# Moving a layer's expert quads from one row into three, and re-ordering the steps of two static schedules

**Profile.** The page is one execution under the profiler, slowest core; times in us unless marked ns, Lnnn a source line. Parts: engine busy times, 40 slices in busy tenths (PEclk is TensorE's granted clock), DMA queues, the critical chain, the costliest instruction groups (busy, mean ns, idle before and its releaser), DMA issues. The chain is left out here.

```text
span 2306.8 us, 41492 instructions
## 1 busy us (share of the span) xinstructions
PE 1673.7 (73%) x14712; PEld 969.8 (42%) x14712; DVE 1443.0 (63%) x2712; ACT 1051.7 (46%) x2312; POOL 934.1 (40%) x1022
## 2 busy tenths in 40 slices
PE   2737877768898997776777775713689997766883
PEld 2613433435566664433343443411234446654331
DVE  4477776666685676686697784424976653323673
ACT  3314345435555555445545546320345653334653
POOL 2103676661323224444545536430047721114565
PEclk9558888988999999988988977755678989987776
DMA  9712132225555562324424323325012237774333
GB/s 258 221 43 64 53 93 75 88 68 170 160 175 155 156 183 83 104 78 125 125 73 137 108 76 96 99 83 189 22 47 82 74 104 236 230 209 133 97 100 91
DMA packets 259654, 274.57 MB, mean 119 GB/s; under 512 B 29452, under 2 KB 221116, under 8 KB 256284
## 3 DMA queue, kind: packets, MB, share of 16 engines
q1 hardware_dynamic: 194896, 199.22, 29.5%
q0 software_dynamic: 21984, 51.94, 7.6%
q10 hardware_dynamic: 42572, 20.76, 3.2%
HBM read 163.88 MB, written 105.58 MB: 117 GB/s over the span
## 5 line engine op out<-in xcount | busy, mean ns | idle before, releaser
L1110 DVE TENSOR_REDUCE row_max_first<-bank_first 128x1 f32<-128x512 f32 (+3 forms) x704 | 400.7, 631 | 111.2 <-PE bank_first L615 109.1
L826 ACT ACTIVATE probs_first<-bank_first 128x512 f32<-128x512 f32 x640 | 334.8, 608 | 132.8 <-PE bank_first L666 74.4
L610 PE MATMUL bank_first<-k_first,q_first 64*128 64x128 bf16 (+3 forms) x1024 | 147.1, 341 | 153.4 <-DVE row_max_first L1110 83.5
L1981 DVE TENSOR_REDUCE row_max_second<-bank_second 128x1 f32<-128x512 f32 (+3 forms) x352 | 201.9, 633 | 62.0 <-PE bank_second L1705 58.8
L1849 ACT ACTIVATE probs_second<-bank_second 128x512 f32<-128x512 f32 x320 | 170.9, 601 | 87.1 <-PE bank_second L1756 84.4
L1915 POOL DMA_INDIRECT expert_in<-normed_second,slot_id_second x128 | 123.6, 966 | 175.7 <-DVE expert_id_second L2069 134.2
L638 PE MATMUL bank_first<-q_first,k_first 64*128 64x512 bf16 (+3 forms) x1024 | 134.8, 328 | 69.5 <-DMA q_first<-max_first 26.1
L694 PE MATMUL out_first<-probs_first,v_first 128*32 128x512 f32 (+3 forms) x2048 | 180.5, 500 | 4.3 <-ACT probs_first L826 4.2
L1931 POOL DMA_INDIRECT late_second<-expert_out,slot_id_second x128 | 125.9, 984 | 67.4 <-issue 38.1
L968 POOL DMA_INDIRECT expert_in<-normed_first,slot_id_first x128 | 128.5, 1004 | 40.3 <-issue 40.0
L1027 POOL DMA_INDIRECT late_first<-expert_out,slot_id_first x128 | 126.3, 987 | 40.1 <-issue 39.5
(11 more groups left out here) (296 smaller groups left out, 3699.6 us busy)
## 6 DMA issues: line engine op xcount, KB each, us to landing
normed_second<-in_moe_w SPq DMA_DIRECT2D x144, 192.0 KB, 2.8
normed_first<-in_moe_w SPq DMA_DIRECT2D x136, 192.0 KB, 2.8
qk_first<-parts_first SPq DMA_DIRECT2D x32, 384.0 KB
q_first<-qk_first SPq DMA_DIRECT2D x96, 128.0 KB
k_first<-qk_first SPq DMA_DIRECT2D x96, 128.0 KB
expert_in<-zeros_first ACTq DMA_DIRECT2D x16, 640.0 KB, 3.9
normed_second<-expert_in SPq DMA_DIRECT2D x36, 256.0 KB, 3.4
expert_out<-late_second POOLq DMA_DIRECT2D x36, 256.0 KB, 3.7
```

The source lines that it names most:

```text
L610: pe.matmul(dst[half][:, c, 0:(i + 1) * P], q[rows, j0 + c, i * P:(i + 1) * P], k[rows, j0 + c, 0:(i + 1) * P], start=(c == 0), stop=False)
L826: act.activation(probs[:, (5 * g + u) % UNITS, half, :], back[use].tile[:], ACT.Exp).then_inc(back[use].taken, 1)
L1110: dve.tensor_reduce(row_max[:, i, h0:h0 + heads], src[:, :, 0:(i + 1) * P], AX.X, ALU.max)\
L1981: dve.tensor_reduce(row_max[:, i, h0:h0 + heads], src[:, :, 0:(i + 1) * P], AX.X, ALU.max)\
```

**Starting point.**

| | us |
| --- | --- |
| median of three | 2306.88 |
| profiled execution, its own time | 2308.68 |
| span of its trace | 2306.8 |
| PE busy | 1673.7 (73%) |
| DVE busy | 1443.0 (63%) |
| ACT busy | 1051.7 (46%) |
| POOL busy | 934.1 (40%) |
| DMA packets moved | 274.57 MB, mean 119 GB/s |
| mean granted clock of TensorE | 0.824 of full speed |

**Reference program.**

```python
xn = layernorm(x)
s = rwkv(xn)                                    # time mix, r/k/v projections, scan over the 512 tokens, sigmoid(r) * y @ Wo
g = silu(dense(xn) + moe8(xn))                  # dense: 16 heads, causal attention, rmsnorm, gated ffn of 512
                                                # moe8: top 2 of 8 experts, silu(x@e1) * (x@e3) @ e2, rmsnorm
x = x + s * g
xn = layernorm(x)
s = attention8(xn)                              # 8 heads, q and k of 3 dims plus a direction term, causal, @ Wo
g = silu(moe16(xn))                             # top 2 of 16 experts with a capacity; silu(gate) * up @ down
x = x + s * g
```

**Modification.**

`EXTRAS2` goes from (2, 10, 11) to (2, 9, 12): the second layer's scatter has rows 2 to 8 (before 2 to 9), its quads are laid beside rows 9, 10 and 11 (before beside row 10 alone), and the combine starts at row 12 (before 11). The lists `SLOT`, `SLOT2` and `COMBINE` have their entries in another order. In `SLOT` the row's `max_rows` and `max_load` go from the end of the slot before to the start of its own, `mix` 1 and the load `xr` to the slot before, `max_split` stays near the end. In `SLOT2` `max_split` and `max_rows` go to the start of the row's own slot, and the last two `exp` of a row into the slot behind. `COMBINE` gets more `rest`. No step is added or taken out.

```diff
--- before.py
+++ after.py
@@ -92,23 +92,25 @@
 
 
 COMBINE = [
-    ("rest", 0), ("gather", 0), ("rest", 0), ("rest", 0), ("znorm", 1), ("rest", 0), ("zT", 1), ("rest", 0), ("combine1", 0),
-    ("rest", 0), ("combine2", 0), ("rest", 0), ("zlogits", 1), ("combine3", 0), ("combine4", 0), ("zstat", 0), ("rest", 0),
+    ("rest", 0), ("rest", 0), ("rest", 0), ("gather", 0), ("rest", 0), ("znorm", 1), ("rest", 0), ("zT", 1), ("rest", 0),
+    ("rest", 0), ("combine1", 0), ("rest", 0), ("combine2", 0), ("rest", 0), ("rest", 0), ("zlogits", 1), ("combine3", 0),
+    ("rest", 0), ("combine4", 0), ("zstat", 0), ("rest", 0), ("rest", 0),
 ]
 LEAD = 0
 EXTRAS = (1, 5, 9)
 SLOT = [
-    ("rkvr", 0, 0), ("xnT", 2), ("exp", -1, 3, 4), ("stacks", 1), ("mix", 0, 1), ("mix", 0, 2), ("exp", 0, 0, 0),
-    ("exp", 0, 0, 1), ("state1", 0), ("values", -1, 3), ("exp", 0, 0, 2), ("state2", 0), ("qk", 2), ("split1", 2),
-    ("exp", 0, 0, 3), ("v", 0), ("rkvr", 0, 1), ("max", 1, 0), ("state3", 0), ("rkvr", 0, 2), ("state4", 0), ("exp", 0, 0, 4),
-    ("exp", 0, 1, 0), ("exp", 0, 1, 1), ("state5", 0), ("exp", 0, 1, 2), ("values", 0, 0), ("exp", 0, 1, 3), ("exp", 0, 1, 4),
-    ("max", 1, 1), ("exp", 0, 2, 0), ("max", 1, 2), ("max", 1, 3), ("values", 0, 1), ("exp", 0, 2, 1), ("max", 1, 4),
-    ("turn", -1, 1), ("split2", 2), ("max", 1, 5), ("max", 1, 6), ("split3", 2), ("attnT", -1), ("exp", 0, 2, 2), ("xr", 0),
-    ("exp", 0, 2, 3), ("keep", 2), ("max", 1, 7), ("max", 1, 8), ("s", 0), ("max", 1, 9), ("max", 1, 10), ("max", 1, 11),
-    ("oproj", -1), ("max", 1, 12), ("mix", 1, 0), ("max", 1, 13), ("max", 1, 14), ("exp", 0, 2, 4), ("h", -1), ("max", 1, 15),
-    ("max", 1, 16), ("max", 1, 17), ("max", 1, 18), ("hT", -1), ("max", 1, 19), ("ffn", -1, 0), ("max", 1, 20), ("ffn", -1, 1),
-    ("max", 1, 21), ("ffn", -1, 2), ("ffn", -1, 3), ("exp", 0, 3, 0), ("exp", 0, 3, 1), ("max_split", 1), ("ffn_down", -1),
-    ("turn", 0, 0), ("max_rows", 1), ("exp", 0, 3, 2), ("max_load", 1), ("values", 0, 2), ("pre", -1), ("exp", 0, 3, 3),
+    ("rkvr", 0, 0), ("max_rows", 0), ("max_load", 0), ("exp", -1, 3, 4), ("xnT", 2), ("rkvr", 0, 1), ("state1", 0),
+    ("mix", 0, 2), ("state2", 0), ("stacks", 1), ("v", 0), ("values", -1, 3), ("exp", 0, 0, 0), ("exp", 0, 0, 1), ("qk", 2),
+    ("exp", 0, 0, 2), ("split1", 2), ("state3", 0), ("state4", 0), ("rkvr", 0, 2), ("exp", 0, 0, 3), ("exp", 0, 0, 4),
+    ("exp", 0, 1, 0), ("exp", 0, 1, 1), ("split2", 2), ("state5", 0), ("exp", 0, 1, 2), ("values", 0, 0), ("exp", 0, 1, 3),
+    ("max", 1, 0), ("exp", 0, 1, 4), ("s", 0), ("max", 1, 1), ("exp", 0, 2, 0), ("max", 1, 2), ("exp", 0, 2, 1), ("max", 1, 3),
+    ("split3", 2), ("turn", -1, 1), ("max", 1, 4), ("max", 1, 5), ("values", 0, 1), ("exp", 0, 2, 2), ("max", 1, 6),
+    ("max", 1, 7), ("attnT", -1), ("max", 1, 8), ("exp", 0, 2, 3), ("max", 1, 9), ("max", 1, 10), ("max", 1, 11),
+    ("oproj", -1), ("max", 1, 12), ("xr", 1), ("exp", 0, 2, 4), ("max", 1, 13), ("max", 1, 14), ("h", -1), ("mix", 1, 0),
+    ("max", 1, 15), ("max", 1, 16), ("values", 0, 2), ("max", 1, 17), ("mix", 1, 1), ("hT", -1), ("max", 1, 18),
+    ("max", 1, 19), ("ffn", -1, 0), ("ffn", -1, 1), ("ffn", -1, 2), ("max", 1, 20), ("ffn", -1, 3), ("max", 1, 21),
+    ("exp", 0, 3, 0), ("max_split", 1), ("ffn_down", -1), ("exp", 0, 3, 1), ("turn", 0, 0), ("keep", 2), ("pre", -1),
+    ("exp", 0, 3, 2), ("exp", 0, 3, 3),
 ]
 
 
@@ -1340,13 +1342,13 @@
                     sp.sem_clear(signal)
 
 
-EXTRAS2 = (2, 10, 11)
+EXTRAS2 = (2, 9, 12)
 SLOT2 = [
-    ("qk", 2), ("max_load", 0), ("split1", 2), ("split2", 2), ("split3", 2), ("values", -1, 1), ("v", 0), ("turn", -1, 0),
-    ("exp", 0, 0, 0), ("max", 1, 0), ("exp", 0, 0, 1), ("max", 1, 1), ("exp", 0, 0, 2), ("max", 1, 2), ("exp", 0, 0, 3),
-    ("max", 1, 3), ("exp", 0, 0, 4), ("max", 1, 4), ("max", 1, 5), ("max", 1, 6), ("values", 0, 0), ("max", 1, 7),
-    ("exp", 0, 1, 0), ("max", 1, 8), ("turn", -1, 1), ("stacks", 2), ("max", 1, 9), ("exp", 0, 1, 1), ("max", 1, 10),
-    ("max_split", 1), ("exp", 0, 1, 2), ("attnT", -1), ("exp", 0, 1, 3), ("exp", 0, 1, 4), ("s", -1), ("max_rows", 1),
+    ("max_split", 0), ("exp", -1, 1, 3), ("qk", 2), ("split1", 2), ("exp", -1, 1, 4), ("max_rows", 0), ("max_load", 0),
+    ("turn", -1, 0), ("split2", 2), ("split3", 2), ("max", 1, 0), ("values", -1, 1), ("v", 0), ("max", 1, 1), ("exp", 0, 0, 0),
+    ("exp", 0, 0, 1), ("exp", 0, 0, 2), ("max", 1, 2), ("exp", 0, 0, 3), ("exp", 0, 0, 4), ("exp", 0, 1, 0), ("max", 1, 3),
+    ("exp", 0, 1, 1), ("max", 1, 4), ("exp", 0, 1, 2), ("max", 1, 5), ("turn", -1, 1), ("values", 0, 0), ("stacks", 2),
+    ("max", 1, 6), ("max", 1, 7), ("max", 1, 8), ("attnT", -1), ("max", 1, 9), ("max", 1, 10), ("s", -1),
 ]
```

**Effect.** New time over old: 0.9767, so faster.

The changed kernel takes 2254.87 us (median of four, 2253.57 to 2258.17) against 2310.26 us for the kernel before in the same comparison: a ratio of 0.9767, 95% interval 0.9741 to 0.9792, 2.3% or some 55 us less (against 2306.88, the median that the prediction had, it is 52). The profiled execution took 2258.17 us, its span 2256.3 us.

A forecast was written before the change was run, and what follows sets the result against it. The prediction took the static step order to decide which engine waits, with GpSimd's gathers holding the second layer's last part. Some 20 us less in each layer, from 2306.88 us, gave 2265 us, range 2215 to 2305.

The forecast's parts named there:

- first term: First layer: mixes put farther ahead of their projections cut TensorE's waits for GpSimd, a quarter of some 80 us, 20 us.
- The caution in the same sentence: First layer: VectorE's maxima end other waits (28.2 us), so only a quarter of the mixes' some 80 us was counted.
- Second term: Second layer: quads beside rows 9 to 11 fill idle TensorE and stretch the gathers less, net some 20 us less.
- the step that failed: Second layer's quads: row 9 goes in almost free, row 11 lengthens the stretch by some 10 to 15 us.
- The strongest other side: All 32 rows: delayed maxima or state steps add 1 us each, no gain in either layer, 2339 us; chance of slower 0.11.

**Why the prediction was right in its time, and where its sum was not.**

The prediction was 2265 us with a range of 2215 to 2305; the kernel took 2254.87 us. The forecast of 42 us less was in the main two terms of 20 us, one for each layer. By the runs with one layer's change alone, the first layer gave 37.7 us (2269.06 against 2306.78) and the second 15.9 us (2290.86 against 2306.77). That the sum came within 11 us is partly luck: the first term was half of what it measured, for another reason than the one given, and the second came from the new order of the row's steps, which the forecast did not count.

**The main cause.** Two thirds of the gain is the new order of the first layer's recurrence against its attention. With only those entries moved (GpSimd's mixes, the projections of r, k and v, the five state steps and the output projection `s`) the kernel took 2270.39 against 2306.78 us, 36.4 us less, and the rest of the first layer's lists added nothing that the noise lets one tell. Within them, two things are needed together. The mixes alone cost 6.7 us (2313.42 us); the projections and state steps alone cost 42 us (2348.77 us), with TensorE waiting 102 us for mixes; both give 36 us.

**What the mechanism is.** Each engine works through its own list in order. The Trainium skill's page "PSUM — Partial Sum Buffer", under "Engine vs sequencer instructions", calls the queues of ScalarE, VectorE and GpSimd strictly first in, first out, and has matmuls start in program order; the traces agree: in the kernel before VectorE stood idle 6.07 us before the maxima of the next row's first unit, with the state steps of the current row behind them in its list.

```profile
379.77 1.29 DVE L1110 TENSOR_REDUCE row_max_first<-bank_first 128x1 f32<-128x512 f32 x2 [6.07 <-PE bank_first L615]
380.98 1.27 DVE L1225 TENSOR_TENSOR_SCAN q_all_first<-expo_first 128x512 f32<-128x512 f32 x1
...
388.51 3.35 DVE L1237 RECIPROCAL k_rel_first<-er_first 128x512 f32<-128x512 f32 x1
...
392.62 3.68 DVE L1110 TENSOR_REDUCE row_max_first<-bank_first 128x1 f32<-128x512 f32 x6
```

It then ran its state steps 3 to 5, from 380.98 to 392.6 us, 11.6 us in one piece, while six reductions became due, TensorE waited 5.28 us for them to free its banks, and ScalarE 9.13 us for TensorE. The new order puts the first of those steps ahead of the maxima, into time that was idle, and the rest nearer to them: with the recurrence's entries alone VectorE's waits for TensorE's scores fell from 87.4 to 28.7 us and ScalarE's for the output of four heads from 99.0 to 49.8 us, and from 300 to 500 us no wait of TensorE for VectorE over 2.5 us is left. (These sums are signs of the mechanism, not its price: they fell as far with the projections and state steps alone, where the waits for mixes took more than they gave. And all of TensorE's waits for maxima together did not shrink, 94.5 us against 88.5.)

One row of the first layer with scatter beside it, by the distance between the same waits of successive rows, was 73.4 us before, some 71.5 with the mixes alone, and 67.9 and 69.1 with all recurrence entries. That is for the rows beside scatter; the mixes alone had won 16.7 us when the last quad was stored (885.4 us before, 868.7) and lost it in the rows beside the gathers (633.4 us before, 653.4), and so did mixes and v projection together (872.4 and 651.6). With the state steps moved too these took 630.9 us. Why the early mixes alone cost time there is not shown. With everything but the early v projection the kernel took 2283.83 us (22.9 us less); with mixes and v projection but the old state steps 2311.16 us (4.4 us more). So with the mixes early the state steps' place is worth 30 us with the v projection late and 41 us with it early, and the early v projection 13.5 us once the state steps are in place (2 us before). That these runs of state steps are the path is read from the timelines; which single step of the five (or `s`) carries most was not tried.

**First term of the prediction, the first layer: right sign, half the size, and the wrong part named.** It said that TensorE's wait for GpSimd's mixes, 14.3 us in three rows, holds some 80 us in sixteen, and took a quarter, 20 us. That was the mis-sized term: it measured 37.7 us. The wait is not there in every row: it was 34.8 us in all, 14.3 in the rows beside scatter, 20.5 in those beside the gathers, none beside the quads. And taking it away alone brought no time over the whole kernel: it fell to 4.3 us, the wait for the next row's operands rose from 28.4 to 55.0 us, and the kernel was 6.7 us slower. Nor did the gain need it gone: with the first layer's whole change 24.9 us of it were left, and with the recurrence's entries alone 1.6 us, at the same time within 1.3 us. The caution in the same sentence, that VectorE's maxima end other waits, pointed at the right engine: it was the place of VectorE's state steps among the maxima that paid.

**Second term, the second layer: near in size (20 forecast, 15.9 measured), with a reason that holds only in part.** The forecast added up row 9's 24 us that are no longer ahead of the quads, 10 to 15 us more beside them, since row 9 would go in almost free there, and 20 to 25 us less behind. With the quads laid beside three rows in place of one and nothing else changed the kernel took 2306.50 against 2306.78 us: nothing. Its trace (7 us longer than that of the kernel before), taken apart in the same three parts, says which term was off. From the first scatter to TensorE's first quad it took 22 us less (196.2 and 173.9 us), as forecast; from there to the last quad stored 42 us more (211.7 and 253.7), not 10 to 15; from there to the end 15.5 us less (203.8 and 188.3), not 20 to 25. So the step that failed is that idle TensorE time beside the quads takes in an attention row almost free. TensorE's idle time from the last scatter to the last quad stored went only from 57 to 51 us, since most of it is waiting for the quads' tiles (51.1 us before, 49.8 with three rows). SyncE's list issues those loads, one quad about every 5.5 us, and the added rows put their own loads into the same list: from the first quad load to the last it took 34 us more (214.7 and 248.8), of which 33 us were spent on entries of attention rows (13.4 and 46.1). This is read from the timelines; no run moved SyncE's loads alone. The gathers did wait less for VectorE's sums (25.7 us before, 8.3) and took 173 in place of 189 us.

The 15.9 us come only with the second layer's new list on top. In that run SyncE spent 31.1 us on attention rows among the quads and TensorE waited 31.9 us for tiles. The way from the first layer's last gather to the second layer's first scatter is 8 us shorter (159.8 against 167.9 us), as it also is with the new list alone (159.7), and the quads' stretch 6 us shorter than with the old list beside three rows.

**What the prediction didn't see: the new list of the second layer needs the new rows.** With quads beside one row it cost 37 us (2344.06 us). Of these, 25 us are in the gathers, where GpSimd waited 51.1 us for VectorE's sums, and 22 us in the stretch from the last scatter to the last quad stored (266.0 against 243.7 us), less the 8 us won at the start. Some of the 22 us are work that was left over: beside scatter, a stretch of 165 us in both, 124 exponentials were finished in place of 133, of 20 a row. Why VectorE's sums come so late under that list with five rows behind the quads is not settled; no run took the list apart.

The Trainium skill's page "Perfetto Trace Analysis", under "Optimization Strategy", says that where the most contended engine changes over time, interleaving the regimes may help. Here it did so only together with the right order inside the rows: the interleaving alone measured 0.3 us.

**The strongest other side** was that maxima or state steps come late and cost 1 us a row, 2339 us. That did not come about. Two parts of the change taken alone cost as much (2348.77 and 2344.06 us), but by other waits: TensorE's for the mixes (102 us), and GpSimd's for VectorE's sums (51.1 us). They show how much a half of such a change can cost, not that this danger was near.

**What to carry to other kernels.**

In a static order across engines a wait in the table of waits is not a price: the one on the mixes (34.8 us) brought nothing when removed alone, and the order that paid 36 us was 42 us slower without it. Look on a timeline for what an engine has behind a wait in its own list, and put work that is ready ahead of it; and test moves that feed each other as a group, since their single effects (+6.7 and +42 us, or 0 and +37 us) don't add up. When a heavy phase is spread over more rows, read the phase before and the phase behind together: here 20 us longer met 16 us shorter. And ask first what the heavy phase is paced by: here TensorE's idle time was waiting for loads, and the rows that were to fill it put loads of their own into the same queue.

**What was not expected of the hardware.**

GpSimd's rate in the second layer's gathers was the same before and after the change, one start about every 1.25 us where they are dense (0.94 us of work and 0.3 us of issue), so 128 of them need some 160 us; the shortest that a run showed was 171.5 us. Its 128 scatters in the second layer, with no idle time between them but 0.3 us of issue each, took 163.5 to 165.3 us from first to last start in all eleven kernels, whether the list laid 7 or 8 rows beside them. SyncE held its queue for about 1.0 us for each 192 KB load of expert weights (4.06 us for four), so the 36 quads, of four such loads and one of tokens each, could not be issued in less than some 197 us at the 5.5 us a quad that the traces show (my estimate).

The mean granted clock of TensorE behind the second layer's quads (a mix of its levels, 1.2 and 2.4 GHz) was 0.67 to 0.70 over the gathers in the kernel before, the changed one and the three with part of the second layer's change, against 0.89 to 0.92 from the last scatter to the last quad stored. TensorE was busy 61 to 70% of the time in the first and 77 to 87% in the second stretch, but in one stretch of 100 us of the changed kernel behind its quads it was busy 82% at a clock of 0.70; no run here tells what of it lowers the clock.
